# Maxima two steps behind their queries, additions ahead of remainders, and eight probability buffers

## The diff under test

Maxima come two steps behind their queries and not one (still one for unit 2 of the causal passes), three behind the last keys and not two, and the row of maxima comes three steps behind the last maximum and not two (still two for that unit). Due dates of maxima move one step earlier, those of queries three. Queries may be placed one step earlier against the ring of three query buffers. VectorE takes the addition of the second head ahead of the remainders of the step before. The ring of probabilities has eight buffers and not six; the room comes from a temporal plane, whose two halves now lie over `v_rows` and over `xb_tmp`.

```diff
--- before.py
+++ after.py
@@ -130,7 +130,7 @@
 CAUSAL = [False, True, False]
 QR = 3
 LEAD = 2
-PR = 6
+PR = 8
 SIDE_BANKS_AT = 4
 
 
@@ -216,8 +216,8 @@
             gf, tasks = FIRST[n, i], maxima(n, i)
             due["R", n, i] = gf - 5
             for x, task in enumerate(tasks):
-                due[task] = gf - 7 - 2 * (len(tasks) - 1 - x) // 3
-            due["Q", n, i] = gf - 10 - 2 * len(tasks) // 3
+                due[task] = gf - 8 - 2 * (len(tasks) - 1 - x) // 3
+            due["Q", n, i] = gf - 13 - 2 * len(tasks) // 3
         gf, start = FIRST[n, 0], due["Q", n, 0]
         for p in range(3):
             due["K", n, p] = start - 1 - 4 * (2 - p)
@@ -232,6 +232,11 @@
 DUE = due_dates()
 
 
+def query_lag(n, i):
+
+    return 1 if CAUSAL[n // 4] and i == 2 else 2
+
+
 def allowed(task, at):
 
     kind, n, *rest = task
@@ -243,12 +248,12 @@
         return max(later(("K", n, 2), 2), later(("V", n, rest[0] - 1), 2) if rest[0] else 0)
     if kind == "Q":
         x = 5 * n + rest[0]
-        free = LAST[(x - 3) // 5, (x - 3) % 5] - 1 if x >= 3 else 0
+        free = LAST[(x - 3) // 5, (x - 3) % 5] - LEAD if x >= 3 else 0
         return max(free, later(("K", n, 2), 2), later(("Q", (x - 1) // 5, (x - 1) % 5), 2))
     if kind == "M":
-        return max(later(("Q", n, rest[0]), 1), later(("K", n, 2), 2))
+        return max(later(("Q", n, rest[0]), query_lag(n, rest[0])), later(("K", n, 2), 3))
     if kind == "R":
-        return later(maxima(n, rest[0])[-1], 2)
+        return later(maxima(n, rest[0])[-1], 1 + query_lag(n, rest[0]))
     if kind == "T":
         b = rest[0]
         return max([later(("V", n, 2), 2)] + ([PRODUCT_AT[max(uses(n - 2, b))] + 1] if n > 1 else []) + ([later(("T", n, b - 1), 0)] if b else []))
@@ -560,12 +565,15 @@
         k_rest = [sb(f"k_rest_{x}", [128, 2, TP], F32R) for x in "ab"]
         q_both = [sb(f"q_both_{x}", [128, QR, 2 * TOK], F32R) for x in "ab"]
         q_row = [sb(f"q_row_{x}", [128, QR, 2 * TOK], F32R) for x in "ab"]
+        v_rows_at = place["end"]
         v_rows = sb("v_rows", [TOK, 2, NT, 2, 64], F32)
         ones_f = sb("ones_f", [TOK, 64], F32)
         p_raw = sb("p_raw", [TOK, PR, 4 * TOK], F32)
         p_sum = sb("p_sum", [TOK, 2, 2, 2 * TOK], F32)
-        xb_tmp = sb("xb_tmp", [128, 2, NODES // 2], F32)
-        o_plane = sb("o_plane", [128, 2, TP], F32R, place["end"] - 4 * NODES // 64 * 64 - 64)
+        tmp_at = place["end"]
+        o_lo = sb("o_lo", [128, TP], F32R, v_rows_at)
+        xb_tmp = sb("xb_tmp", [128, 2, NODES // 2], F32, tmp_at)
+        o_hi = sb("o_hi", [128, TP], F32R, tmp_at)
         max_part = sb("max_part", [TOK, QR, 2, 2, 5], F32)
         max_col = sb("max_col", [TOK, QR, 2, 33], F32)
         bo_parts = sb("bo_parts", [128, FB, 2], F32R)
@@ -775,7 +783,7 @@
                 return xb_hi[:, n, :], xb_lo[:, n, :]
             if n < 8:
                 return [(k_both[0][:, 0, :], k_both[1][:, 0, :]), (k_rest[0][:, 0, :], k_rest[1][:, 0, :]),
-                        (o_plane[:, 0, :], o_plane[:, 1, :]), (k_both[0][:, 1, :], k_both[1][:, 1, :])][n - 4]
+                        (o_hi[:, :], o_lo[:, :]), (k_both[0][:, 1, :], k_both[1][:, 1, :])][n - 4]
             return oc_hi[:, n - 8, :], oc_lo[:, n - 8, :]
 
         ROLE_SLOT = {"k": 0, "v": 1, "q": 2}
@@ -1888,11 +1896,11 @@
                 for task in largest[6:]:
                     maximum(*task[1:])
                 for g in range(first, end):
+                    if STEP[g][3] == 1:
+                        add_second_head(g)
                     if g > first:
                         for task in SIDE[g - 1]:
                             last_out(task)
-                    if STEP[g][3] == 1:
-                        add_second_head(g)
                     for what, *at in SIDE[g]:
                         if what == "M":
                             maximum(*at)
```

## The computation

```python
# spatial expert (float32; idx_s, idx_t: the experts that the router chose)
q, k, v = split(xn @ in_w[idx].T + in_b[idx]);  q = q * HD ** -0.5
att = softmax(einsum('bthd,bshd->bhts', q, k));  o = einsum('bhts,bshd->bthd', att, v)
spatial_out = o @ out_w[idx].T + out_b[idx]
# temporal expert: the same with its own weights, logits masked to s <= t, and xt added to the output
# cross attention: q from spatial_out, k and v from temporal_out
x = x + fused;  x = x + gelu(ln(x) @ mlp_w1.T + mlp_b1) @ mlp_w2.T + mlp_b2
```

## Baseline

| what | before |
|---|---|
| time, median of 3 runs | 1874.95 us (1872.63 to 1875.15) |
| profiled execution, its own time | 1872.27 us |
| its span in the trace | 1870.2 us |
| TensorE matmul (PE) busy | 1660.2 us, 89% |
| VectorE (DVE) busy | 1299.5 us, 69% |
| ScalarE (ACT) busy | 711.6 us, 38% |
| GpSimd (POOL) busy | 679.1 us, 36% |
| mean granted TensorE clock | 0.966 |
| TensorE busy from 640 to 1540 us, by stretches of 100 us | 86 to 96% |

### Its profile

The page is one execution under the profiler, slowest core; times in us unless marked ns, Lnnn a source line. Parts: engine busy times, 40 slices in busy tenths (PEclk is TensorE's granted clock), DMA queues, the critical chain, the costliest instruction groups (busy, mean ns, idle before and its releaser), DMA issues. The chain is left out here.

```text
span 1870.2 us, 32821 instructions
## 1 busy us (share of the span) xinstructions
PE 1660.2 (89%) x10735; PEld 1382.3 (74%) x10735; DVE 1299.5 (69%) x2681; ACT 711.6 (38%) x1346; POOL 679.1 (36%) x815
## 2 busy tenths in 40 slices
PE   2899988876899999998998988899999996899998
PEld 1788657755777777777877777778877875697896
DVE  7778768885768667875665766777878798673332
ACT  1223211024755445555555542355645453120110
POOL 3213001102546344352433236133343367373440
PEclk9999999987999999999999999999999998899999
DMA  3101000011031000030000000000000002121111
GB/s 114 35 7 46 12 6 25 16 56 40 13 128 46 23 18 7 7 123 12 13 12 13 7 1 18 23 12 13 7 12 7 7 1 84 39 67 40 45 34 55
DMA packets 24795, 58.11 MB, mean 31 GB/s; under 512 B 2538, under 2 KB 4806, under 8 KB 24014
## 3 DMA queue, kind: packets, MB, share of 16 engines
q1 hardware_dynamic: 24650, 56.18, 9.3%
HBM read 44.87 MB, written 11.30 MB: 30 GB/s over the span
## 5 line engine op out<-in xcount | busy, mean ns | idle before, releaser
L1794 DVE TENSOR_REDUCE max_part<-ps 125x2 f32<-125x500 f32 x520 | 327.7, 672 | 113.9 <-PE ps L2330 99.2
L1373 ACT ACTIVATE p_raw<-ps 125x500 f32<-125x500 f32 x520 | 296.8, 586 | 281.4 <-PE ps L2373 273.9
L1081 POOL TENSOR_TENSOR p_sum<-p_sum,p_raw 125x250 f32<-125x250 f32 x200 | 150.4, 752 | 341.2 <-ACT p_raw L1373 339.2
L2388 PE MATMUL ps<-p_raw,v_rows 125*64 125x250 f32 x2080 | 247.6, 379 | 0.0
L2388 PEld LDWEIGHTS ps<-p_raw,v_rows 125*64 125x64 f32 x2080 | 142.9, 137 | 72.3 <-issue 3.5
L2330 PE MATMUL ps<-k_both_a,q_both_a 128*125 128x250 f32 x520 | 144.7, 295 | 37.6 <-issue 22.7
L1634 DVE TENSOR_SCALAR onehot<-iota_h,win_key,key_t 125x320 f16 x453 | 174.8, 386 | 0.5 <-issue 0.4
L2272 PE MATMUL ps<-xa_hi,w_hi 128*128 128x418 f32 (+1 forms) x448 | 152.3, 340 | 24.5 <-POOL w_lo L947 9.0
L2369 PE MATMUL ps<-q_both_a,k_both_a 128*125 128x250 f32 x520 | 154.0, 316 | 15.6 <-issue 12.1
L1633 DVE TENSOR_SCALAR onehot<-iota_h,low_t 125x125 f16 x453 | 130.9, 289 | 47.3 <-issue 27.8
L2369 PEld LDWEIGHTS ps<-q_both_a,k_both_a 128*125 128x125 f32 x520 | 98.1, 189 | 71.4 <-issue 60.5
(11 more groups left out here) (396 smaller groups left out, 3856.4 us busy)
## 6 DMA issues: line engine op xcount, KB each, us to landing
w_raw<-in_w_mlp SPq DMA_DIRECT2D x32, 256.0 KB, 2.6
w_raw<-in_w_gps SPq DMA_DIRECT2D x16, 256.0 KB, 2.6
w_raw<-in_w_tp SPq DMA_DIRECT2D x16, 256.0 KB, 2.6
w_raw<-in_w_sp SPq DMA_DIRECT2D x12, 256.0 KB, 2.7
w_raw<-in_w_cr SPq DMA_DIRECT2D x12, 256.0 KB, 2.7
d_xt<-xb_hi SPq DMA_DIRECT2D x1, 2508.0 KB, 9.4
d_xt<-xb_lo SPq DMA_DIRECT2D x1, 2508.0 KB, 15.0
xa_hi<-d_xt SPq DMA_DIRECT2D x1, 2508.0 KB, 9.7
```

The source lines that it names most:

```text
L1081: pool.tensor_tensor(total, total, halves[0], ALU.add).then_inc(s_add_a, 1)
L1373: act.activation(p_raw[:, g % PR, :], ps[0:TOK, g % 2, 0:4 * TOK], ACT.Exp, scale=SCALE).then_inc(s_exp, 1)
L1794: dve.tensor_reduce(part[:, y, :, j], ps[0:TOK, bank, 0:4 * TOK].rearrange("p (h k) -> p h k", h=2), AX.X, ALU.max)\
L2388: ins = pe.matmul(ps[r, bank, 0:2 * TOK], v_rows[:, n % 2, kt, h, :], p_raw[:, (g - 1 + h) % PR, cols], start=(b == 0 and x == 0), stop=last)
```

## Expected

The prediction took TensorE, busy about nine tenths of the attention passes, as the bound, so time could only come from its pauses: about 15 plus about 4 less perhaps 2 gives 17 us, or 1858 us, range 1846 to 1872.

## On the chip

The kernel now needs 1.7% less time.

The changed kernel takes 1841.89 us (median of 4 runs, 1839.03 to 1844.35) against 1873.89 us: a ratio of 0.9829 with a 95% interval of 0.9815 to 0.9844, or 32 us less.

What follows compares the result with a forecast made beforehand.

Steps and rivals of the forecast that it cites:

- Queries and their maxima: TensorE's first maximum product waiting for VectorE's query remainders: about 15 of 22.7 us recovered, covered in nearly every unit.
- The turn of the maxima: TensorE's wait for the column of maxima: a turn one step later takes about 4 of 11.3 us.
- the sum: Whole kernel: about 15 and about 4 us recovered, perhaps 2 us back, so 17 us less, or 1858 us.
- The waits for banks: Maxima waiting for a bank that VectorE still reads: the 9.4 us stay, with as many maxima in as many steps.
- The order on VectorE: Additions first on VectorE: a few early sums, remainders perhaps half a microsecond later, now tolerated.
- The clock: TensorE's busy time: the prediction said only that the arithmetic itself does not change, and gave it no term.
- What came back: New collisions of shifted tasks: perhaps 2 us comes back.
- The buffers: Eight probability buffers for ScalarE's exponentials: little, at most 7.5 us of their idle time left for buffers.

## Afterwards

### Why the direction was right and the size wrong

**The main cause.** The attentions run in 12 passes of five units of queries, cut into steps. The kernel got 32 us faster mainly because the side tasks that feed the scores (the linear layers for keys, queries and values, the maxima of the scores, and the turn of those maxima into a row) were placed with more room between them, so that TensorE, the bound engine, paused less for small works of VectorE and ScalarE. With the new placement alone (lags, due dates, earlier release of query buffers) the kernel took 1848.7 us, 24.2 us less than the 1872.93 us beside it; with the placement alone taken out of the change it took 1872.09 us, a ratio of 0.9993 with an interval of 0.9984 to 1.0003. The rest, about 8 to 11 us, needs VectorE's new order on top of the new placement; the eight buffers bring nothing. TensorE's idle time fell from 210.0 to 187.8 us and its busy time for the same matmuls by 7.2 us.

**Queries and their maxima: the mechanism right, the size too high.** The prediction read the 19 pauses that the profile puts down to "issue" on the maxima's line, 22.7 us, as waits for the queries' remainders, and forecast 15 us back. They fell to 11.7 us, by 11.0. In the example, the second unit of pass 7, TensorE stood idle for 1.61 us ahead of the unit's first maximum before the change and not at all after it, although the last remainder starts 3.6 us behind the start of the last query matmul. Matched with the plan, all 19 stand at the first maximum of a unit. The kernel before has 14 pauses of 21.0 us in all at first maxima one step behind their queries; 13 of them are among the 19, and one of 1.6 us is booked under the remainder's own name. The other six, 3.3 us, stood two or three steps behind already. After the change the four units that kept one step still pause for 5.2 us, and six units with two steps for 6.5 us. Two steps thus help, but they do not cover the wait "in nearly every unit", as the prediction had it.

**The turn of the maxima: right, and small.** TensorE waited 11.3 us for the column of maxima that it turns into a row, and 4 of them were forecast to go; the wait went to 8.6, by 2.7. Two pauses of 3.9 us of it belong to the openings of passes 0 and 8, where the change moves nothing, so that only 3.4 us could have gone. With the old lags put back alone the same wait was 16.7 us and the kernel took 1855.88 us.

**The failed step: the sum had only two kinds of waits.** The prediction added 15 and 4 us for the two waits above, took off 2 and stopped at 17 us. The two waits brought 11.0 and 2.7, less than their terms, so more than half of the 32 us came from what the sum had at nothing. Four things were left out of it or wrongly held fixed.

1. The first scores of units. "issue" on the scores' line was 12.1 us before and 1.8 after. Three pauses of 2.3 us were the row of maxima, turned in time but copied by ScalarE only behind the outputs of a key task. With the turn one step further ahead of the unit all three are gone, 6.9 us. The other 3.5 us of the difference are two pauses, of 2.6 and 0.9 us, that stayed and are now put down to an exponential. The Trainium skill says in "PSUM — Partial Sum Buffer", section "Engine vs sequencer instructions", that the queues of ScalarE and VectorE are strictly first in, first out; this trace agrees: in the kernel before, the row's copy at 1040.36 us stands behind four outputs of a key task and one exponential, 2.5 us after its turn began at 1037.85 us.
2. The waits for banks. The prediction said that the 9.4 us of maxima waiting for a bank would stay; they fell to 3.3. Linear layers waiting for a bank of maxima went from 5.0 to 1.8 us, and those waiting for the copy of a query's row from 6.1 us to none. Together 15.4 us (6.1 + 3.2 + 6.1). With the new order and the old placement these three stood at 6.5, 3.3 and 6.1 us, with the new placement and the old order at 5.8, 5.0 and none: both parts of the change are in them.
3. The order on VectorE, priced at almost nothing. With the remainders put back ahead of the addition alone the kernel took 1852.54 us, 10.7 us more, and maxima and linear layers waited 10.8 us for maxima and not 5.1. On the old placement the same order (with the eight buffers) brought 0.8 us, within the noise, though VectorE's own wait for the queries' high parts fell from 73.7 to 47.4 us. There the maxima's pauses under "issue" grew from 22.7 to 24.8 us while those for banks shrank, and within the attention 3.3 us less idle time met 3.4 us more busy time. That the order pays only where the maxima can bear later remainders fits these numbers, but no run separates it from the clock.
4. The clock. The prediction said that the arithmetic does not change and had its time at nothing; 7.2 us of busy time went. Between the first score and the last, TensorE's clock was at the lower of its two levels, 1.2 instead of 2.4 GHz, for 38.5 us before and 24.9 us after. Half of that difference, 6.8 us, is an estimate of what it gives back, and the busy time there fell by 9.0 us (1020.44 to 1011.47); outside it rose by 1.8. In the causal passes 4 and 5 the granted clock rose from 0.98 to 1.00. "TensorE: Matmul & The Clock Gate" of the Trainium skill, section "What's actually happening", gives just these two levels, and this case's clock records agree, with shares of 0.5 and 1.0 and no other. Before the change the clock fell at 518.5, 890.6, 965.7 and 1464.0 us, each time within 1.4 us behind the end of a pause of TensorE of 2.75, 2.30, 2.27 and 1.81 us; these four pauses are gone after the change, and so are these four falls, while a new pause of 1.79 us, ended at 1321.0 us, has a fall behind it at 1322.3. It is no rule, for two other pauses of 2.3 and 2.6 us were followed by none, and one fall in each trace has no pause of over 0.4 us near it. Nor was the clock isolated by a run: the kernel with the new order on the old placement had less idle time there than the kernel before (85.7 against 89.0 us) and more time at the lower level (48.8 against 38.5).

**What came back: more than forecast.** The prediction took off 2 us for new collisions. Scores waiting for exponentials rose from 12.9 to 19.7 us, half of it (3.4 us) only under a new name, as said in point 1. Maxima waiting for remainders and query rows under their own names rose from 3.9 to 10.6. Of these, 5.7 us are a new pause of 1.4 us in each causal pass: the last queries are now placed one step ahead of a maximum of unit 3 that uses their bank. With the due dates put back alone those four pauses are gone, and the kernel is still 5.6 us slower.

**The buffers: right.** With six buffers the kernel took 1839.86 us against 1841.89 with eight, and between the first score and the last the two have the same busy time (1011.5 us) and idle time (63.5 us).

**The books.** By line, the waits changed by -11.0 (maxima, "issue"), +6.7 (maxima, queries' parts), -2.7 (turns), -10.3 (scores, "issue"), +6.8 (scores, exponentials), -6.1 (maxima, banks), -3.2 and -6.1 (linear layers, banks): -25.9 us, while other waits and gaps gave 3.7 back, which leaves the 22.2 us of idle time. With 7.2 us of busy time that is the 29.4 us between the spans.

### What to carry to other kernels

When a planner's lags are changed, list every pause of the bound engine in the stretch, not only those on the line that the lag names, and match each with the task that it stands before: short pauses of 1 to 2 us at one recurring place are worth adding up, and an "issue" pause ahead of a matmul with several semaphores may be the copy of a small row far back in another engine's queue. A reordering of a helper engine can be worth nothing alone and 10 us once the consumer is given a step more, so try it both with and without its partner. Where the granted clock in a stretch is below 1, look for falls of the clock right behind the pauses that a change removes: here four such falls went with their pauses, and an estimate puts them at 6.8 of the 32 us.

### What the runs showed of the hardware that was not expected

The same 10735 matmuls cost between 1651.0 and 1663.4 us of busy time across these kernels (the change with six buffers; the new order on the old placement), a spread of 12.4 us. It lies in the attention, where the busy time ran from 1011.5 us, with 24.9 us at the lower clock, to 1023.9 us, with 48.8. The kernels with fewer pauses tend to the low end, but not strictly. On ScalarE, two copies of 0.37 us each that stood behind five other instructions became a pause of 2.29 us on TensorE.
